# A graph network in one launch: the first attention's projection moves into its gather pass, and the typed products go tile by tile

## The edit

- A class `ThirdNodes` joins the `gat` pass: node tiles that are complete are divided, multiplied by `W_ff` and normalized between the halves, one tile every two halves; the last tiles follow after the last addition.
- The look-up of scores in `gat` uses one pair of PSUM regions instead of two, and waits for the reduction of the half before.
- The `n3_` stage loses that part. Its typed products, sums, transposes and relation rows go tile by tile, in PSUM banks of their own; the sums go matrix by matrix (k, v, q), and ScalarE begins each matrix as its product ends.
- The decoding stage goes away; its steps stand in the tail of `c2`.
- Of each seven stores of layer 0's table three are issued by ScalarE; so are the last three output stores.

```diff
 # c2: the tail with the decoding steps
             def vector_tail(self, dve, p_done):
+                dve.wait_ge(p_done, HALVES)
                 for s in range(self.TAIL, self.TAIL + self.STEPS):
                     self.vector_step(dve, s, self.in_tail(s, (0, 3, 5, 7, 9, 10)))
+                    self.decoded(dve, s - self.TAIL)
                 nc.vector.tensor_copy(v_tab, self.v_new)
...
+            def decoded(self, dve, i):
+                step = Chain(dve, self.d_v, (0, 3, 5, 6, 7, 8, 10, 12, 13, 13, 13)[i])
+                if i == 0:
+                    step(nc.vector.tensor_scalar(small[:, 0:NT], s_degree, 1.0, None, ALU.add))
+                    for z in range(2):
+                        step(nc.vector.tensor_copy(dec_b[:, z * Q_W:(z + 1) * Q_W], place_bank(1, z)))
...
+                elif i == 8:
+                    dve.wait_ge(self.d_up, 1)
+                    nc.vector.tensor_copy(dec_T.rearrange("p j e -> p (j e)"), ps[:, 2048:2048 + 7 * P]).then_inc(self.d_sb, 1)
...
+        class ThirdNodes:
+            FIRST_HALF, TAIL, STEPS = 24, 2 * DONE, 5
...
+            def vector(self, dve, m, b):
+                if b == 0:
+                    self.vector_step(dve, m, [(h, t, 1) for h, t in ((4, m - 2), (2, m - 1), (0, m)) if underway(t)])
+
+            def vector_tail(self, dve):
+                for m in range(DONE, DONE + 3):
+                    self.vector_step(dve, m, self.in_tail(2 * m, (0, 2, 4)))
+
+            def vector_step(self, dve, m, todo):
+                if not todo:
+                    return
+                need(dve, self.raised, min(2 * m, 2 * DONE + 2) if isinstance(m, int) else 2 * m)
+                need(dve, self.lowered, m)
+                settle(nc.vector)
+                for h, t, w in todo:
+                    if h == 4:
+                        self.normalized(dve, t, w)
+                    elif h == 2:
+                        self.added_up(dve, t, w)
+                    else:
+                        self.divided(dve, t, w)
+                dve.sem_inc(self.stepped, 1)
+
+            def divided(self, dve, t, w):
+                step = Chain(dve, self.a_v, 4 * t)
+                dve.wait_ge(self.sums.added, 4 * t + 24 if w == 1 else 2 * HALVES)
...
+            def tensor_step(self, pe, m, b, w):
+                if b == 0:
+                    pe.wait_ge(self.stepped, m + 1)
+                    for i in range(w):
+                        last = nc.tensor.transpose(self.sums_bank(w)[:, P * i:P * (i + 1)], self.A[:, D * i:D * (i + 1)], ident[:, :])
+                else:
+                    pe.wait_ge(self.lowered, m + 1)
+                    for i in range(w):
+                        last = nc.tensor.matmul(self.product_bank(w)[:, D * i:D * (i + 1)], self.aT[:, P * i:P * (i + 1)], w_of["L1_gnn_W_ff"], start=True, stop=True)
+                last.then_inc(self.raised, 1)
...
 # gat: each half ends with a step of the nodes
+            def node_step(of, eng, w, j):
+                if nodes:
+                    of(eng, 4 * w - nodes.FIRST_HALF // 2 + j // 2, j % 2)
...
-                o_ps = n_b * 512 + z * 4 * tab_w if gat else z * 512
+                o_ps = z * 4 * tab_w if gat else z * 512
...
-                            need(pe, scored, 2 * n - 2 if gat else 2 * n + z - 1)
+                            if gat:
+                                need(pe, v_s, 2 * n - 1)
+                            else:
+                                need(pe, scored, 2 * n + z - 1)
...
-        attention_pass("gat", d_src, t2, D + H, 0, v_tab, 3 * H, True)
+        attention_pass("gat", d_src, t2, D + H, 0, v_tab, 3 * H, True, ThirdNodes)
 # n3_: TensorE's order
...
-                def first(k):
-                    transposed_sums(k)
-                    project(k)
-                    transposed_features(k)
...
-                def turn(k, more):
-                    typed(k)
-                    rows(k, more)
+                def turn(k, more):
+                    for i in range(GT):
+                        raise_kv(k, i, 1 if more or i + 1 < GT else 0)
+                        if more or i + 1 < GT:
+                            typed(*tile_at(k, i + 1))
+                        rows(k, i, 0)
+                        if more or i + 2 < GT:
+                            features(*tile_at(k, i + 2))
+                        rows(k, i, 1)
                 ahead(pe, first, turn)
 # n3_: ScalarE's order
...
+                def turn(k, more):
+                    for i in range(GT):
+                        lower_kv(k, i)
+                        if more or i + 1 < GT:
+                            typed(*tile_at(k, i + 1))
+                        rows(k, i, 0)
+                        if more or i + 2 < GT:
+                            features_T(*tile_at(k, i + 2))
+                        if more or i + 3 < GT:
+                            features(*tile_at(k, i + 3))
+                        rows(k, i, 1)
 # layer 0's table: four of seven stores by SyncE, three by ScalarE
...
+        BY_SP = 4
-                    for i, number in enumerate(numbers(sp, GT * k, GT)):
+                    for i, number in enumerate(numbers(sp, GT * k, BY_SP)):
```

More of the change, by code:

```diff
@@ L1001, in _, with table_out_rest @@
             def _(act):
+                def table_out_rest(act, k):
+                    act.wait_ge(xw_rdy, k + 1)
+                    for i, number in enumerate(numbers(act, GT * k + BY_SP, GT - BY_SP)):
+                        act.dma_start(t0[bass.ds(P * number, P), :], acc_gcn[:, bass.ds(GC * k + D * (BY_SP + i), D)]).then_inc(t0_rest, 16)
                 act.wait_ge(order_up, 1)
@@ L1007, in _ @@
                     nc.scalar.activation(x_T[k % 2], pair(4), ACT.Copy).then_inc(x_sb, 1)
+                    if k == AHEAD - 1:
+                        with act.Fori(0, AHEAD) as g:
+                            table_out_rest(act, g)
+                with act.Fori(AHEAD, NG) as g:
+                    table_out_rest(act, g)
+                act.wait_ge(t0_rest, 16 * NG * (GT - BY_SP))
             @block.tensor
@@ L1360, in __init__ @@
                 self.a_v, self.r_v, self.x_v, self.z_v, self.y_v, self.rows_rdy, self.stored = (sem("n2_" + n) for n in ("a", "r", "x", "z", "y", "rows", "dma"))
+                self.d_v, self.d_up, self.d_sb, self.d_out, self.d_deg = (sem("dec_" + n) for n in ("v", "up", "sb", "out", "deg"))
                 o = NODES_AT
@@ L1520, in tensor_tail @@
                     self.tensor_step(pe, s, self.in_tail(s, (0, 1, 2, 7, 8, 9)))
+                    if s == self.TAIL + 4:
+                        pe.wait_ge(self.d_v, 5)
+                        nc.tensor.transpose(ps[0:NT, 3072:3072 + P], small[:, 0:NT], ident[:, :]).then_inc(self.d_deg, 1)
+                        nc.tensor.matmul(ps[:, 2048 + 6 * P:2048 + 7 * P], ident[:, :], ident[:, :], start=True, stop=True)
+                    if s == self.TAIL + 6:
+                        pe.wait_ge(self.d_v, 10)
+                        for j, k in BLOCKS:
+                            last = nc.tensor.transpose(ps[0:k, 2048 + j * P:2048 + (j + 1) * P], s_lo[:, j * P:j * P + k], ident[:, :])
+                        last.then_inc(self.d_up, 1)
+                    if s == self.TAIL + 7:
+                        pe.wait_ge(self.d_v, 11)
+                        nc.tensor.matmul(ps[:, 3584:3584 + NT], deg_T, rank_hot, start=True, stop=True).then_inc(self.d_deg, 1)
             def tensor_step(self, pe, s, todo):
@@ L1554, in sync @@
                     store(DONE + i, i)
+                sp.wait_ge(self.d_sb, 1)
+                sp.dma_start(s_loT[0:6 * P, :].rearrange("(j p) e -> p j e", p=P), dec_T[:, 0:6, :]).then_inc(self.d_out, 16)
+                sp.dma_start(s_loT[6 * P:SC, :], dec_T[0:SC - 6 * P, 6, :]).then_inc(self.d_out, 16)
+                sp.wait_ge(self.d_out, 32)
                 sp.wait_ge(self.stored, 16 * NT)
[L1557 to L1562, removed]
         dec_a, dec_b, dec_h, dec_i = (arena[:, i * SC:(i + 1) * SC] for i in range(4))
@@ L1565, in build @@
         dec_T = arena[:, 4 * SC:4 * SC + 7 * P].rearrange("p (j e) -> p j e", j=7)
[L1566 to L1605, removed]
@@ L1612, in attention_pass @@
+        def attention_pass(which, idx, table, width, keep, tab, tab_w, head_last, Nodes=None):
             new_stage()
@@ L1692, in windows, with node_step_behind @@
             def windows(eng, body):
-                body(0)
-                body(1)
-                with eng.Fori(2, WINDOWS) as w:
+                unrolled = 4 if nodes else 2
+                for w in range(unrolled):
                     body(w)
+                with eng.Fori(unrolled, WINDOWS) as w:
+                    body(w)
+            nodes = Nodes(sums) if Nodes else None
+            def node_step(of, eng, w, j):
+                if nodes:
+                    of(eng, 4 * w - nodes.FIRST_HALF // 2 + j // 2, j % 2)
+            def node_step_behind(of, eng, j):
```

(161 more changed lines are left out.)

222 lines of the change are left out of this document (151 added, 71 removed).

## What the kernel has to compute

```python
# layer 0: two GCN convolutions, then a product
h = relu(segment_sum(norm * (x @ W1)[src], dst) + b1)
h = relu(segment_sum(norm * (h @ W2)[src], dst) + b2)
x = layernorm(x + h @ Wfc + bfc)
# layer 1: attention over each node's incoming edges, 8 heads
z = layernorm(x) * ln_gamma + ln_beta
z = z @ W_in + b_in
e = leaky_relu((z @ W_u + b_u)[src] + (z @ W_v)[dst], 0.2)
probs = segment_softmax(e, dst)
agg = segment_sum(z.reshape(N, 16, 8)[src] * probs[:, None, :], dst).reshape(N, 128)
x = layernorm(x + agg @ W_ff + b_ff)
# layer 2: k, q, v by node type (8 types, each a mix of 4 basis products), then by relation (8)
k, q, v = (sum(comp[node_type, b] * (x @ basis[b]) for b in range(4)) for each of k, q, v)
kt = einsum('nhi,thij->tnhj', k, relation_att)[edge_type, src]
vt = einsum('nhi,thij->tnhj', v, relation_msg)[edge_type, src]
# softmax over dst of (q[dst] * kt).sum(-1), sum of vt, a product by type, relu
x = layernorm(x + out2)
# layer 3: per-edge gates, summed by src
x = layernorm(x + out3)
```

## The kernel as it stood

| what | before |
| --- | --- |
| measured time, median of 3 | 7792.52 us |
| profiled execution, its own time | 7775.33 us |
| its span | 7773.5 us |
| busy: TensorE, VectorE, ScalarE, GpSimd | 5046.9, 4683.8, 3283.9, 4929.6 us |
| start of the `c1` pass (first instruction) | 1326.7 us |
| decoding stage, first instruction to the next stage's | 3547.3 to 3561.4 us |
| last addition of the `gat` pass ends | 4747.7 us |
| `n3_` stage, first instruction to the next stage's | 4748.7 to 5145.5 us |
| last output store issued | 7770.7 us |

### One profiled run, no edit

One profiled execution on the slowest core, in us unless ns is written; L12 is line 12 of the kernel. 1 busy time (PEld: TensorE's weight loads), 2 busy tenths in 40 slices (PEclk: granted clock), 3 DMA queues, 4 the chain that ended last, 5 costly groups with the idle time before them and its releaser, 6 DMA issues. The chain is left out here.

```text
span 7773.5 us, 118650 instructions
## 1 busy us (share of the span) xinstructions
PE 5046.9 (65%) x26514; PEld 3790.0 (49%) x26515; DVE 4683.8 (60%) x12672; ACT 3283.9 (42%) x7820; POOL 4929.6 (63%) x4975
## 2 busy tenths in 40 slices
PE   8777774666666777772555557865666665777774
PEld 6565653444454555551444444435555543555553
DVE  8766664555555777774445545436666566566666
ACT  0222221444444455540444434435666641555553
POOL 0677775777776777764777770037777700777774
PEclk9666656888887888885666668977877777899997
DMA  0222221222223222233666672457777722666665
GB/s 27 62 53 56 53 53 47 54 54 55 55 54 47 54 54 55 55 51 92 180 181 180 180 163 86 142 170 221 233 226 226 220 69 82 206 202 198 201 202 141
DMA packets 818177, 921.29 MB, mean 119 GB/s; under 512 B 120930, under 2 KB 657002, under 8 KB 817706
## 3 DMA queue, kind: packets, MB, share of 16 engines
q0 software_dynamic: 198144, 441.54, 22.6%
q1 hardware_dynamic: 399322, 367.00, 15.7%
q10 hardware_dynamic: 220496, 110.59, 4.9%
HBM read 724.85 MB, written 193.87 MB: 118 GB/s over the span
## 5 line engine op out<-in xcount | busy, mean ns | idle before, releaser
L788 POOL DMA_INDIRECT arena<-t,stage_idx x3328 | 3267.0, 982 | 1246.6 <-issue 994.3
L827 PE MATMUL ps<-arena 128*128 128x128 f32 (+2 forms) x8320 | 1775.9, 373 | 788.8 <-DMA arena<-t,stage_idx 650.6
L827 PEld LDWEIGHTS ps<-arena 128*128 128x128 f32 x8320 | 1558.4, 255 | 1054.4 <-issue 959.9
L836 DVE TENSOR_TENSOR arena<-arena,ps 128x512 f32 (+2 forms) x1040 | 834.6, 803 | 746.8 <-PE ps L827 671.7
L744 POOL DMA_INDIRECT d_rec<-arena x784 | 780.8, 996 | 446.0 <-issue 248.5
L2669 POOL DMA_INDIRECT arena<-t,stage_idx x832 | 831.2, 999 | 296.8 <-issue 224.5
L824 PE MATMUL ps<-int_tmp 128*128 128x512 bf16 (+1 forms) x1664 | 548.8, 398 | 631.5 <-DVE arena L836 348.9
L1866 PE MATMUL ps<-arena 128*128 x2496 | 391.9, 294 | 583.2 <-DVE arena L2092 326.8
L1268 PE MATMUL ps<-arena 128*128 128x416 f16 x3328 | 720.4, 367 | 0.0
L1200 ACT ACTIVATE arena<-arena 128x128 f16<-128x128 f16 x1664 | 662.3, 480 | 6.9
L1866 PEld LDWEIGHTS ps<-arena 128*128 128x128 f32 (+1 forms) x2496 | 346.1, 204 | 639.1 <-issue 617.3
(11 more groups left out here) (447 smaller groups left out, 8311.2 us busy)
## 6 DMA issues: line engine op xcount, KB each, us to landing
spill<-arena ACTq DMA_DIRECT2D x208, 512.0 KB
arena<-spill SPq DMA_DIRECT2D x208, 512.0 KB
arena<-t,stage_idx POOLq DMA_INDIRECT x4160
arena<-d_loT SPq DMA_DIRECT2D x208, 256.0 KB
arena<-s_loT SPq DMA_DIRECT2D x104, 512.0 KB, 4.5
arena<-key_d SPq DMA_DIRECT2D x98, 512.0 KB
t<-arena SPq DMA_DIRECT2D x98, 512.0 KB, 3.0
d_rec<-arena POOLq DMA_INDIRECT x784
```

Of the source, the lines that this page charges most:

```text
L788: pool.indirect_dma_start(out=rows[r][:, i, :], out_offset=None, in_=table, in_offset=bass.IndirectOffsetOnAxis(ap=stage_idx[:, 8 * r + i: ...
L827: return nc.tensor.matmul(self.banks[i // 4][:, bass.ds(self.slot[i], self.width)], weights, rows, start=False, stop=False, skip_group_che ...
L836: nc.vector.tensor_tensor(at, at, got, ALU.add).then_inc(self.added, 1)
```

## Expected

TensorE was taken to bound the typed stage, GpSimd's gathers the attention pass. Terms: -53 + 16 + 4 - 16 = -49 us, of which 47 were kept, giving 7745 us, between 7718 and 7777.

## Measured

Run time stayed within half a per cent, down by 0.49%.

The kernel takes 7750.33 us, the median of five runs (7730.1 to 7762.44), against 7790.09 us before (five runs, 7782.46 to 7796.77): a ratio of 0.9951, with a 95% interval from 0.9941 to 0.9962, about 38 us. The profiled execution of the changed kernel took 7730.1 us, a span of 7728.3 us.

What follows compares the result with a forecast made beforehand.

Steps and rivals of the forecast that it cites:

- The typed stage: Typed and relation products after the attention pass, 397.8 us: going tile by tile closes most waits, leaving about 345 us, 53 less.
- TensorE's remaining work: In the stage of typed products: 341.8 us of TensorE's work stay after the projection and one set of transposes leave.
- What the projection held up: In the stage of typed products: a group's projection and normalization stop the typed products seven times.
- The last four tiles: After the attention pass's last addition: division, transposes, product and normalization form a chain of about 16 us.
- The pass that takes the moved work: Attention pass, bound by GpSimd's gathers: its loop keeps its pace with the moved work, costing 0 to 8 us.
- a pass with heavier node work: The second convolution: heavier node work than the first, yet as many gathers in 800 us, 626 against 627.
- The small parts: Decoding stage folded into a tail 8 us, table stores on two queues 6 us, last outputs 2 us less.
- the decoding: Decoding stage of 14.4 us folds into a tail with idle VectorE; last copy and store stay, 8 us less.
- the output: The last outputs at the kernel's end: 2 us less.
- The table's term: Of 28 table stores in 20.99 us, three in seven go to a second queue: 6 us less.
- the 4 us allowed: The sum's entry of 4 us, with the attention pass's loop expected to cost 0 to 8 us.
- the strongest way to be slower: VectorE's and ScalarE's added waits hold back each half of the pass by 1 us: 104 us more, about 7850; slower 0.05.

## Review

### Why the prediction came out right, and which of its terms were off

The main cause of the 38 us gained is the order of the typed products, with the PSUM banks and the copies that go with it. Tile by tile, TensorE has other tiles' relation products to run while VectorE sums a tile, and goes from 180.29 to 200.00 us busy in 200 us. With the stage put back to group by group, and everything else of the change left in, the kernel took 7786.03 us, as long as before (ratio 1.0006, 0.9997 to 1.0016) and 40.8 us longer than the changed kernel on the same chip.

- **The typed stage: right in its mechanism, too small by 23 us.** The forecast was that its waits would close and that it would take 345 us instead of 397.8. The waits closed (12.3, 8.2 and 17.2 us became 1.2, 0.0 and 0.2 us), and the stage alone took 321.9 us, 23 us less than forecast. The term that was mis-sized is TensorE's remaining work, put at 341.8 us by adding the busy times of the groups. Matmuls overlap where they run on without a stop: one tile takes 6.34 us, and 49 x 6.34 = 310.7 us. In the changed kernel the same groups' busy times add up to 351.0 us in a stage of 321.9 us. TensorE's rows of the kernel before showed it already: 362.7 us of busy time and 50.1 us of waits in front of it make 412.8 us, in a stretch of 397.8. The Trainium skill says in "Perfetto Trace Analysis", section Identifying the Most-Contended Engine, that matmul busy time isn't a good measure of how close TensorE is to its limit, because pipelined instructions look smaller in the trace. Here it misleads the other way: the groups' times add up to more than the stage.
- **What the projection held up: a wrong premise.** The projection and the normalization were said to stop the typed products seven times; the waits for them, 12.4 us, all stand in front of the first group (4748.7 to 4767.0 us), and the other six groups' projections ran between the relation products without a wait.
- **The last four tiles: right.** A chain of about 16 us behind the last addition was forecast; 15.8 us were measured, against 1.0 us before.
- **The pass that takes the moved work: too small a price.** The forecast was 0 to 8 us, since a pass with heavier node work had kept its pace. The pass to its last addition took 1192.8 to 1202.8 us in five traces with the moved work, and 1179.8 to 1186.3 us in three traces without it: 16 us between the means. So the move alone earns nothing: it takes 16.4 us off the typed stretch and costs 16 us in the pass. What it missed is the length of the gathers themselves. GpSimd's idle time between the pass's 832 gathers is 262 to 263 us in all eight traces, so nothing holds their issue back; but the gathers take 830 to 835 us instead of 822 to 827. About 6 us more pass between the last gather and the last addition (95.9 to 104.0 us, against 95.0 to 95.7). The pass's look-up of scores was changed too, and no run puts it or the moved work back alone, so which of the two does this stays open.
- **The small parts: right.** 16 us were forecast. The first traces show 7.0 us for the decoding, 3.4 us for the table's stores (1324.1 to 1320.7 us; 4.1 us counted from the end of the sorting's last scatter) and 2.4 us for the output. With all three undone the kernel took 17.5 us longer, but in that run's trace the sorting, in which no line differs, ended 6 to 8 us later too. The table's term was put at 6 us: the second queue's twelve stores begin only after ScalarE's last copy and take 0.88 us each. The Trainium skill says in "DMA: Bandwidth & Descriptors", section Rules for kernel authors, that spreading DMAs over engines doesn't help bandwidth and only saves time of issue. What this case shows is the issue alone: 13.13 and 10.53 us on two queues side by side in place of 20.99 us on one; whether the transfers themselves took less wasn't read.
- **The term that was missing: passes that nobody touched.** The second attention pass and layer 3 took 2581.2 to 2585.9 us in four traces with the change, against 2562.9 to 2567.2 us in three without it. Each gather of layer 3 takes 1009 to 1012 ns instead of 996 to 999, and 832 x 13 ns = 11 us of the 19; the gathers of the second attention pass, 993 and 996 ns in the changed kernel's two traces instead of 984 and 986, are the other 8. The forecast had no such term, because no line of these passes differs. What differs is GpSimd's own program, which lost a loop of seven small operations. With that loop put back on data that nothing reads, the gathers of layer 3 took 1000 ns, the two passes together 2571.2 us, two thirds of the way back, and the ratio to the kernel before went from 0.9951 and 0.9959 to 0.9924 (0.9908 to 0.9941). Writing out more code for the other engines in the kernel before changed nothing (0.9997).

The forecast of 7745 us lies near the measured 7750.33 us because its errors cancel. Its sum was -49 us; the typed stage gave 23 us more, the untouched passes took 19 us, the attention pass 12 us more than the 4 us allowed, and the small parts gave 3 us less: -49 - 23 + 19 + 12 + 3 = -38 us. That the strongest way to be slower, a stall of each half of the pass by 1 us, didn't come true was right, but the pass isn't free either: its gathers take longer.

### What to carry to other kernels

Where one engine's stage stops again and again for another's short sums, order the work so that a finished tile's products fill the wait of the next, and size the stage by the pitch of an uninterrupted run, not by the sum of busy times. Moving work into a pass that another engine bounds is worth only what it takes off, less what the pass's last tiles and its slower pace cost: here the two were equal. After any change, compare the stretches that weren't touched as well; a gain can be lost there.

### What the runs showed that was not expected

GpSimd's indirect transfers change their duration with GpSimd's own program, and in more than one pass. The mean of the sorting's 784 scatters is 996 to 999 ns in three traces without the change, 1005 to 1010 ns in four with it and 1002 ns with the seven small powers put back; that of layer 3's 832 gathers is 996 to 999, 1009 to 1012 and 1000 ns. In the `gat` pass the loop changes nothing: 988 to 993, 998 to 1004 and 1004 ns. So it isn't a common speed of the engine, and it isn't its idle time in the typed stage either, since the sorting comes 3.5 ms earlier. Which property of the program sets it stays open.

In the `gat` pass the growth sits in particular gathers. Of its 832, the 174 to 181 that run at the same time as one of VectorE's sums of two 128x512 tiles take 1.08 to 1.09 us in the mean in three traces without the change and 1.13 to 1.15 us in five with it; all others take 0.96 to 0.97 us in both. About 177 x 0.05 us = 9 us is what the pass's gathers gained. Why a gather beside such a sum is longer, and longer still after the change, wasn't tried.
